# Two layers of attention and feed-forward on one core each: the tasks in new, written-out orders

### Which function is being tuned?

```python
h = _layernorm(x) * (1 + ca) + sa
x = x + ga * _L0_attn_ref(h, ...)      # 16 heads of 8, causal, with a linear bias
h = _layernorm(x) * (1 + cb) + sb
x = x + gb * _L0_ffn_ref(h, ...)       # RMS norm, router, 8 experts of 352, top 2
h = _layernorm(x) * (1 + ca) + sa      # sa ... gb: of the second layer from here
x = x + ga * _L1_attn_ref(h, ...)      # layer norm, 8 heads of 16, full attention
h = _layernorm(x) * (1 + cb) + sb
x = x + gb * _L1_ffn_ref(h, ...)       # inputs and weights rounded to 4-bit blocks of 16

def fp4_linear(x, w):
    xq = fp4_quant_dequant(x)
    wq = fp4_quant_dequant(w)
    return jnp.einsum('bsk,nk->bsn', xq, wq)
```

### What does the change do?

Both lists of tasks are written out as text instead of being made by `tasks` and its helpers, and their order is new. MP waits for the last score tile alone instead of for each of them. A wrapper around each engine's handle, `Once`, remembers the highest value waited for on each semaphore and leaves out a wait for that value or a lower one. The instructions that compute are the same.

```diff
-        last = len(self.score_tiles) - 1
-        for s in range(self.tiles):
-            for n, tile in enumerate(self.score_tiles):
-                order.append(("S", s, *tile))
-                if n == 1 and s:
-                    order.append(("M", s - 1))
-                follow()
...
+class Once:
+
+    def __init__(self, engine):
+        self.engine, self.seen = engine, {}
+
+    def wait_ge(self, semaphore, value):
+        if self.seen.get(semaphore.name, 0) < value:
+            self.seen[semaphore.name] = value
+            self.engine.wait_ge(semaphore, value)
...
         if kind == "MP":
 
             s = k[0]
-            for tile in att.score_tiles:
-                self.slot("S", s, *tile).wait_read(dve)
+            self.slot("S", s, *att.score_tiles[-1]).wait_read(dve)
...
+FIRST_TASKS = listed("""
+    MC.0 HT.0 HT.1 KB.0 KB.1 QB.0 QB.1 K.0 KE.0.0 KE.0.1 KE.0.2 Q.0 KE.0.3 S.0.0.0 S.0.0.1 Q.1 HIGH.0 S.0.0.2 S.0.0.3
+    S.0.1.0 MOD.0 MOD.1 S.0.1.1 KE.1.0 K.1 S.0.1.2 KE.1.1 S.0.1.3 S.0.2.0 KE.1.2 KE.1.3 HIGH.1 S.0.2.1 S.0.2.2 S.0.2.3
+    LOW.0 MOD.2 MOD.3 HIGH.2 MP.0 LOW.1 HIGH.3 S.1.0.0 S.1.0.1 M.0 S.1.0.2 Q.2 T.0.0 T.1.0 S.1.0.3 V.0 LOW.2 T.2.0
...
+SECOND_TASKS = listed("""
+    HT.0 HT.1 KB.0 QB.0 KB.1 QB.1 K.0 Q.0 KE.0.0 S.0.0.0 S.0.0.1 K.1 S.0.1.0 KE.0.1 Q.1 S.0.1.1 KE.1.0 S.0.2.0 KE.1.1
+    S.0.2.1 S.0.3.0 S.0.3.1 MP.0 S.1.0.0 S.1.0.1 M.0 V.0 S.1.1.0 S.1.1.1 Q.2 T.0.0 T.1.0 K.2 KE.2.0 S.1.2.0 S.1.2.1
...
+    F1.1.9 F1.1.10 FQ.1.3 F1.1.11 F1.1.12 FQ.0.4 FQ.1.4 XT.1 FQ.0.5 FQ.1.5 FQ.0.6 GU.2 FQ.1.6 FQ.0.7 FQ.1.7 GV.2 GU.3
+    FQ.2.0 FQ.2.1 FQ.2.2 GV.3 FQ.2.3 TR.0 FQ.2.4 FQ.3.0 FQ.3.1 TR.1 FQ.3.2 FQ.2.5 DN.0 FQ.3.3 FQ.3.4 FQ.2.6 FQ.2.7
+    TR.2 FQ.3.5 FQ.3.6 FQ.3.7 X.0 TR.3 DF.1 DN.1 X.1
+""")
...
-    first = lambda att: [("K", 0), ("KE", 0, 0), ("Q", 0)] + [("KE", 0, i) for i in range(1, att.per)]
-
-    between = {
-        (0, 2): [("MOD", 0)], (0, 3): [("Q", 1)], (0, 4): [("MOD", 1)], (0, 5): [("K", 1)],
-        (0, 7): [("MOD", 2)], (0, 11): [("MOD", 3)], (1, 3): [("V", 0)]}
-    for n in range(4):
-        between.setdefault((0, 6 + n), []).append(("KE", 1, n))
-    for e in range(EH):
-        between.setdefault((0, 9 + e) if e < 3 else (1, 0), []).append(("HIGH", e))
-        between.setdefault((1, 0), []).append(("LOW", e))
...
-    c_tasks = L1.tasks(turned + halves + first(L1) + [("K", 1)],
-                       {(0, 1): [("KE", 1, 0), ("KE", 1, 1)], (0, 2): [("Q", 1)], (0, 4): [("V", 0)]})
...
-    c_tasks += [*one[:4], ("GV", 3), ("TR", 0), one[4], ("TR", 1), *two[:3], one[5], *two[3:5], *one[6:], ("DN", 0),
-                ("X", 0), ("TR", 2), ("DF", 1), *two[5:], ("TR", 3), ("DN", 1), ("X", 1)]
+    a_tasks, c_tasks = FIRST_TASKS, SECOND_TASKS
...
         @block.vector
         def _(dve):
+            dve = Once(dve)
```

More of the change, by code:

```diff
@@ L219, in wait, with dma_start @@
         engine.wait_ge(semaphore, value)
+class Once:
[5 more added lines that the diff above has]
+            self.engine.wait_ge(semaphore, value)
+    def dma_start(self, dst, src):
+        return self.engine.dma_start(dst, src)
 def wait_all(engine, waits):
@@ L1419, in sync, with listed @@
         sp.wait_ge(self.sem["stored"], 16 * (TB // self.HB))
+def listed(text):
+    return [tuple(int(part) if part.isdigit() else part for part in word.split(".")) for word in text.split()]
+FIRST_TASKS = listed("""
+    MC.0 HT.0 HT.1 KB.0 KB.1 QB.0 QB.1 K.0 KE.0.0 KE.0.1 KE.0.2 Q.0 KE.0.3 S.0.0.0 S.0.0.1 Q.1 HIGH.0 S.0.0.2 S.0.0.3
+    S.0.1.0 MOD.0 MOD.1 S.0.1.1 KE.1.0 K.1 S.0.1.2 KE.1.1 S.0.1.3 S.0.2.0 KE.1.2 KE.1.3 HIGH.1 S.0.2.1 S.0.2.2 S.0.2.3
+    LOW.0 MOD.2 MOD.3 HIGH.2 MP.0 LOW.1 HIGH.3 S.1.0.0 S.1.0.1 M.0 S.1.0.2 Q.2 T.0.0 T.1.0 S.1.0.3 V.0 LOW.2 T.2.0
+    S.1.1.0 S.1.1.1 T.3.0 K.2 KE.2.0 T.0.1 T.1.1 S.1.1.2 LOW.3 KE.2.1 S.1.1.3 KE.2.2 T.2.1 T.3.1 S.1.2.0 PV.0.0
+    S.1.2.1 KE.2.3 T.0.2 S.1.2.2 T.1.2 S.1.2.3 T.2.2 MP.1 S.2.0.0 T.3.2 PV.0.1 S.2.0.1 M.1 PV.0.2 PV.0.3 HIGHP.4
+    S.2.0.2 HIGHP.5 LOW.4 T.4.0 Q.3 S.2.0.3 T.5.0 S.2.1.0 LOW.5 T.6.0 K.3 T.7.0 S.2.1.1 KE.3.0 HIGHP.6 KE.3.1 S.2.1.2
+    LOW.6 W3H.0 S.2.1.3 T.4.1 T.5.1 S.2.2.0 KE.3.2 OT.0 PV.1.0 KE.3.3 T.6.1 S.2.2.1 T.7.1 S.2.2.2 S.2.2.3 T.4.2 T.5.2
+    T.6.2 MP.2 S.3.0.0 T.7.2 S.3.0.1 S.3.0.2 HIGHP.7 LOW.7 M.2 PV.1.1 PV.1.2 PV.1.3 S.3.0.3 T.8.0 T.9.0 W3H.1 S.3.1.0
+    S.3.1.1 OT.1 T.10.0 S.3.1.2 T.11.0 S.3.1.3 W3L.0 S.3.2.0 W3H.2 T.8.1 T.9.1 S.3.2.1 T.10.1 W3H.3 S.3.2.2 T.11.1
+    PV.2.0 T.8.2 T.9.2 S.3.2.3 MP.3 W3L.1 T.10.2 T.11.2 M.3 T.12.0 T.13.0 GATES.0 T.14.0 T.15.0 T.12.1 PV.2.1 T.13.1
+    T.14.1 PV.2.2 PV.2.3 T.15.1 WO.0 T.12.2 T.13.2 T.14.2 OT.2 T.15.2 PV.3.0 PV.3.1 PV.3.2 PV.3.3 W3L.2 OT.3.0 OT.3.1
+    W3L.3 P1.0 P1.1 P2.0 P2.1
@@ new lines @@
+""")
+SECOND_TASKS = listed("""
+    HT.0 HT.1 KB.0 QB.0 KB.1 QB.1 K.0 Q.0 KE.0.0 S.0.0.0 S.0.0.1 K.1 S.0.1.0 KE.0.1 Q.1 S.0.1.1 KE.1.0 S.0.2.0 KE.1.1
+    S.0.2.1 S.0.3.0 S.0.3.1 MP.0 S.1.0.0 S.1.0.1 M.0 V.0 S.1.1.0 S.1.1.1 Q.2 T.0.0 T.1.0 K.2 KE.2.0 S.1.2.0 S.1.2.1
+    S.1.3.0 S.1.3.1 MP.1 KE.2.1 T.0.1 T.1.1 T.0.2 S.2.0.0 T.1.2 M.1 S.2.0.1 T.0.3 T.1.3 Q.3 S.2.1.0 S.2.1.1 T.2.0
+    T.3.0 S.2.2.0 K.3 KE.3.0 S.2.2.1 T.2.1 T.3.1 KE.3.1 S.2.3.0 S.2.3.1 MP.2 PV.0.0 PV.0.1 T.2.2 T.3.2 S.3.0.0 S.3.0.1
+    M.2 T.2.3 S.3.1.0 S.3.1.1 T.3.3 PV.0.2 S.3.2.0 S.3.2.1 T.4.0 T.5.0 PV.0.3 T.4.1 S.3.3.0 T.5.1 S.3.3.1 OT.0 T.4.2
+    T.5.2 MP.3 F1.0.0 M.3 F1.0.1 F1.0.2 F1.0.3 F1.0.4 F1.0.5 F1.0.6 F1.0.7 T.4.3 T.5.3 T.6.0 T.7.0 T.6.1 T.7.1 T.6.2
+    F1.0.8 T.7.2 PV.1.0 F1.0.9 F1.0.10 PV.1.1 F1.0.11 T.6.3 F1.0.12 T.7.3 PV.1.2 PV.1.3 XT.0 OT.1 GU.0 F1.1.0 F1.1.1
+    F1.1.2 GV.0 F1.1.3 GU.1 GV.1 F1.1.4 FQ.0.0 F1.1.5 F1.1.6 FQ.1.0 F1.1.7 FQ.0.1 F1.1.8 FQ.1.1 FQ.0.2 FQ.1.2 FQ.0.3
+    F1.1.9 F1.1.10 FQ.1.3 F1.1.11 F1.1.12 FQ.0.4 FQ.1.4 XT.1 FQ.0.5 FQ.1.5 FQ.0.6 GU.2 FQ.1.6 FQ.0.7 FQ.1.7 GV.2 GU.3
+    FQ.2.0 FQ.2.1 FQ.2.2 GV.3 FQ.2.3 TR.0 FQ.2.4 FQ.3.0 FQ.3.1 TR.1 FQ.3.2 FQ.2.5 DN.0 FQ.3.3 FQ.3.4 FQ.2.6 FQ.2.7
+    TR.2 FQ.3.5 FQ.3.6 FQ.3.7 X.0 TR.3 DF.1 DN.1 X.1
@@ L1422, in adaln_two_layers @@
+""")
 def adaln_two_layers(nc, i, out):
     L0, L1 = Attention("a", 16, True), Attention("c", 8, False)
-    turned = [("HT", 0), ("HT", 1)]
-    halves = [(kind, half) for kind in ("KB", "QB") for half in range(len(HALVES))]
-    first = lambda att: [("K", 0), ("KE", 0, 0), ("Q", 0)] + [("KE", 0, i) for i in range(1, att.per)]
-    between = {
-        (0, 2): [("MOD", 0)], (0, 3): [("Q", 1)], (0, 4): [("MOD", 1)], (0, 5): [("K", 1)],
-        (0, 7): [("MOD", 2)], (0, 11): [("MOD", 3)], (1, 3): [("V", 0)]}
@@ L1431, in adaln_two_layers @@
-    for n in range(4):
-        between.setdefault((0, 6 + n), []).append(("KE", 1, n))
-    for e in range(EH):
-        between.setdefault((0, 9 + e) if e < 3 else (1, 0), []).append(("HIGH", e))
-        between.setdefault((1, 0), []).append(("LOW", e))
-    a_tasks = L0.tasks([("MC", 0)] + turned + halves + first(L0), between)
-    split = {(3, 2): [("HIGHP", 4), ("LOW", 4), ("HIGHP", 5), ("LOW", 5)], (7, 0): [("HIGHP", 6), ("LOW", 6), ("W3H", 0)],
-             (7, 2): [("HIGHP", 7), ("LOW", 7), ("W3H", 1)], (11, 0): [("W3H", 2)], (11, 1): [("W3L", 0)], (11, 2): [("W3L", 1), ("W3H", 3)]}
@@ L1439, in adaln_two_layers @@
[L1439 to L1444, removed]
-    c_tasks = L1.tasks(turned + halves + first(L1) + [("K", 1)],
-                       {(0, 1): [("KE", 1, 0), ("KE", 1, 1)], (0, 2): [("Q", 1)], (0, 4): [("V", 0)]})
-    norm = [[("F1", k, n) for n in range(Fp4Phase.NORM + Quantizer.STEPS)] for k in range(2)]
@@ L1610, in _ @@
         def _(sp):
+            sp = Once(sp)
             sp.dma_start(X[:, :, :], i["x"].rearrange("(t p) d -> p t d", p=P)).then_inc(loaded["x"], 16)
@@ L1650, in _ @@
         def _(pool):
+            pool = Once(pool)
             def zeros(n, phase):
@@ L1831, in _ @@
         def _(act):
+            act = Once(act)
             def high(act, e):
@@ L1870, in _ @@
         def _(pe):
+            pe = Once(pe)
             for kind, *k in a_tasks:
```

### What did one profiled run look like?

The page is one execution under the profiler, slowest core; times in us unless marked ns, Lnnn a source line. Parts: engine busy times, 40 slices in busy tenths (PEclk is TensorE's granted clock), DMA queues, the critical chain, the costliest instruction groups (busy, mean ns, idle before and its releaser), DMA issues.

```text
span 218.1 us, 3267 instructions; the slowest of 8 cores (215.7 to 218.1 us)
## 1 busy us (share of the span) xinstructions
PE 197.3 (90%) x982; PEld 118.6 (54%) x982; DVE 155.9 (71%) x456; ACT 115.5 (53%) x225; POOL 85.2 (39%) x100
## 2 busy tenths in 40 slices
PE   7999789989988889999999998977989999998773
PEld 2545466456645437776677684444546445263453
DVE  0558877658776576899699854955988666459892
ACT  2664987585765534545535354056098575451340
POOL 8100483976567344778799942310000001001000
PEclk9999999999999999999999999999999998899799
DMA  4699920000000054056990000000000000000001
GB/s 112 136 240 315 301 66 0 3 0 0 2 5 0 3 106 138 3 100 109 239 225 5 0 0 3 0 2 0 2 0 3 0 0 0 3 0 0 0 7 46
DMA packets 9087, 11.85 MB, mean 54 GB/s; under 512 B 2839, under 2 KB 5847, under 8 KB 9070
## 3 DMA queue, kind: packets, MB, share of 16 engines
q1 hardware_dynamic: 8350, 10.85, 20.2%
q10 hardware_dynamic: 720, 0.79, 1.4%
HBM read 11.35 MB, written 0.28 MB: 53 GB/s over the span
## 4 chain that ended last, share of the span: by engine, by line
PE 63%; DVE 16%; ACT 12%; issue 4%; DMA 2%; POOL 1%; ACTq 0%; DVEq 0%
PE banks L904 11%; PE banks L545 9%; PE banks L564 8%; PE banks L527 6%; PE banks L943 4%; PE banks L509 4%; ACT a_pt L642 3%; PE banks L258 3%; DMA X<-in_x 2%; ACT a_head_keys L629 2%; PE banks L580 2%; PE banks L1305 2%; ACT c_pt L642 1%; PE banks L531 1%; PE banks L1887 1%
## 5 line engine op out<-in xcount | busy, mean ns | idle before, releaser
L258 PE MATMUL banks<-zeros_bf 128*128 128x512 bf16 x138 | 36.6, 399 | 1.4 <-POOL zeros_bf L1691 1.4
L704 DVE CUSTOM_DVE_ANT_0 last_weights<-banks,mask 128x256 bf16<-128x256 f32 (+2 forms) x64 | 28.3, 488 | 9.8 <-PE banks L527 9.3
L642 ACT ACTIVATE a_pt<-banks 128x384 f32<-128x384 f32 (+1 forms) x48 | 23.5, 533 | 4.8 <-PE banks L545 4.3
L707 DVE TENSOR_REDUCE c_negmax<-banks 128x1 f32<-128x512 f32 x32 | 20.6, 684 | 5.3 <-PE banks L527 5.3
L258 PEld LDWEIGHTS banks<-zeros_bf 128*128 128x128 bf16 x138 | 13.6, 102 | 17.5 <-issue 5.6
L306 POOL TENSOR_TENSOR f_rstd<-f_mv,power 128x2 f32<-128x2 f32 x2 | 1.5, 727 | 53.3 <-DVE f_mv L292 53.3
L642 ACT ACTIVATE c_pt<-banks 128x512 f32<-128x512 f32 x32 | 17.7, 600 | 7.7 <-PE banks L545 7.2
L545 PE MATMUL banks<-qs,a_head_keys 128*128 128x256 f32 (+2 forms) x64 | 18.3, 349 | 2.8 <-ACT a_pt L642 1.7
L1688 POOL TENSOR_TENSOR w_low<-w_raw,w_high 128x704 fp32r<-128x704 f32 x8 | 13.4, 1698 | 17.3 <-DVE maxparts L719 17.0
L527 PE MATMUL banks<-a_head_keys,qs 128*128 128x256 f32 (+2 forms) x64 | 19.8, 363 | 0.2 <-issue 0.2
L904 PE MATMUL banks<-moe_y_high,w_high 128*128 128x512 f32 x44 | 18.5, 421 | 0.2
(11 more groups left out here) (247 smaller groups left out, 410.0 us busy)
## 6 DMA issues: line engine op xcount, KB each, us to landing
moe_rows<-moe_share_dram SPq DMA_DIRECT2D x8, 256.0 KB, 9.3
w_raw<-in_W1T SPq DMA_DIRECT2D x2, 704.0 KB, 11.5
w_raw<-in_W2T SPq DMA_DIRECT2D x2, 704.0 KB, 14.9
moe_rows<-moe_share_dram SPq DMA_DIRECT2D x4, 192.0 KB, 8.2
w_raw<-in_W3P SPq DMA_DIRECT2D x1, 704.0 KB, 16.1
w_single<-in_W3S SPq DMA_DIRECT2D x1, 704.0 KB, 17.1
wv_wide<-in_Wv SPq DMA_DIRECT2D x1, 512.0 KB, 5.0
moe_rows<-moe_share_dram SPq DMA_DIRECT2D x4, 128.0 KB, 10.1
```

The source lines that it names most:

```text
L258: self.nc.tensor.matmul(bank[:, 0:n], self.zeros[:, 0:P], self.zeros[:, 0:n], start=True, stop=True)
L642: nc.scalar.activation(sh["pt"][:, g % 2, h % 4, start:start + width], self.transposed_bank(n)[0][:, 0:width], ACT.Exp)\
L704: last = nc.vector.tensor_tensor_reduce(sums, bank[:, c:c + keys], sh["mask"][:, S - keys:S], 1.0, LOWEST, ALU.add, ALU.max, top)
L707: last = nc.vector.tensor_reduce(top, bank[:, c:c + keys], AX.X, ALU.max)
```

### How long did it take before?

| what | value |
|---|---|
| time, median of 3 runs | 220.96 us (220.73 to 220.98) |
| time of the profiled execution | 219.86 us |
| its span on the slowest core (core 3) | 218.1 us |
| spans of the eight cores | 215.7 to 218.1 us |
| PE, DVE, ACT, POOL busy | 90%, 71%, 53%, 39% of the span |
| chain that ended last | PE 63%, DVE 16%, ACT 12%, issue 4%, DMA 2% |
| dummy matmuls (L258) | 36.6 us of PE's 197.3 busy |

### What did the forecast say?

With no arithmetic removed, it priced the places where an engine is idle or a wait ends last. The sum was 220.96 + 2.5 - 1.5 - 0.5 - 0.8 - 1.0 = 219.7 us, range 216.5 to 222.5.

### Did it help?

The edit saved 0.77% of the run time.

| what | before | after |
|---|---|---|
| time, median of 20 runs each | 220.89 us | 219.64 us |
| ratio | | 0.9923, 95% interval 0.9902 to 0.9943 |
| lowest run | 220.34 us | 217.11 us |
| spans by core, profiled execution | 215.7 to 218.1 us | 210.3 to 220.1 us |
| instructions of the slowest core | 3267 | 2997 |

The kernel is 0.8% faster. More telling is the spread: the cores of the kernel before lie within 2.4 us of each other, those of the kernel after within 9.8 us. The profiled execution is one of the slower ones (221.87 us), so I compare its cores with each other. The first view is the list of cores (span, mean granted TensorE clock).

What follows compares the result with a forecast made beforehand.

Steps and rivals of the forecast that it cites:

- ScalarE is in order, so the next copies wait, K.1 waits for a bank, and the scores wait behind it: Start of the first attention: HIGH.0 waits for weights, holding MOD.0, MOD.1, K.1 and the scores; first maxima later than 24.20 us.
- The loss: Start of the first attention: HIGH.0, right behind Q.1 on ScalarE, waits for weights landing about 21.9 us; put at 2.5 us.
- the refund: First attention, after the stall: HIGH's work is then already done, which gives back a part; no separate size given.
- The term for the middle: Rest of the new orders between, where TensorE is 90 to 96% busy: a gain of perhaps 1 us, a guess.
- The start of the second attention: K.1 behind the first scores, V's eviction behind the first maxima: maxima up to 1.8 us sooner, counted as 1.5.
- The end: X.0 (0.41 us) moves behind the last quantizer steps and one step moves into a wait: 0.5 us gained in all.
- The waits: The gap of 0.23 us ahead of each pair of maxima shrinks in eight places: 0.8 us gained.
- The way to the other side: HIGH.0's stall costs its full 4 us where weights land last, the middle gives nothing: about 222.2 us; slower by over 0.2%: 0.32.

### Why was the prediction right in its sum and wrong in two of its terms?

The forecast was 219.7 us against 220.96, as a sum of one loss and four gains; measured were 219.64 against 220.89. The sum held by luck, because two errors cancelled: a loss that was put at 2.5 us and was 5.7, and gains that were put at 3.8 us and were 7.0. By times, the gains are 1.2 us for the waits left out, 2.3 for the new order of the second attention and the last layer, and 3.5 for the new order of the first attention without the stall.

**The main cause.** The change gains 7.0 us, and two early tasks in it give 5.7 back. With the first two splits of the expert weights (HIGH.0 and HIGH.1) moved late on ScalarE and nothing else changed, the new kernel took 213.90 us (ratio 0.9689, interval 0.9667 to 0.9711) instead of 219.64. HIGH.0 stands where its data are not there yet: ScalarE waited 0.4 to 6.8 us by core, and the slowest core, with 6.78 us, had its first maxima (the row maxima of its first tile of scores) at 30.89 us, where a core that waited 0.69 us had them at 24.26. That HIGH.0 stands early is enough by itself for a loss of this size: moved early in the old kernel, it cost 5.0 us (225.90 against 220.92). How the 5.7 us divide between the two splits in the new order is open; with HIGH.0 alone two places later it took 217.71 us, 1.9 less.

**The step "ScalarE is in order, so the next copies wait, K.1 waits for a bank, and the scores wait behind it" was right.** With HIGH.0 two places later, behind the copy that frees that bank, the first maxima came at 23.89 us on a core that still waited 2.21 us. The Trainium skill, page "PSUM — Partial Sum Buffer", section "Engine vs sequencer instructions", calls ScalarE's queue strictly first in, first out. The trace agrees: copies whose matmuls had ended by 18.7 us began at 24.95, right behind the instruction that waited 6.78 us.

**Its size was wrong.** The loss was put at 2.5 us (at most 4, for which no row stood: 21.9 less 19.2 is 2.7), and it was 5.7. Four things were off.

First, the beginning of the wait. It was counted from 19.2 us, the end of the queries' copy in the old order, where that copy stood behind MOD.0's. In the new order it ended at 17.5 us on the slowest core, and ScalarE came to HIGH.0 at 17.2 to 18.2 us by core.

Second, the landing. The 14.4 us were the latest of the eight cores (11.1 to 14.4) in one execution of the old kernel; in the new kernel's profiled execution the same load took 10.9 to 16.8 us. On the slowest core the wait was therefore 6.8 us and not 2.7: 1.7 us from the earlier beginning and 2.4 from the later landing.

Third, TensorE's clock. In the old kernel with HIGH.0 early, where TensorE stood idle for 2.75 us behind the load, its granted clock then fell to 0.62 and 0.74 in two windows of 8 us, that is to 1.2 GHz for much of them, and the tile after the delayed one took 14.55 us instead of 12.34. In the new kernel that tile took 13.38 us on the slowest core, with a granted clock of 0.70 in the window 28 to 36 us, and 11.69 on the two cores whose clock stayed at 1.00. With dummy matmuls in the old kernel's wait the clock stayed at 1.00, and its time with HIGH.0 early fell from 225.90 to 223.90 us, with waits of up to 2.7 us still there. That is a net gain: the dummy matmuls put off the first maxima by some 2.6 us even on a core that did not wait (26.75 against 24.17). The Trainium skill, page "TensorE: Matmul & The Clock Gate", section "HAM oscillation — how this bites in real kernels", tells of a kernel in which waits for loads drop the clock, so that the next piece of work starts at the low one; the windows here agree (0.62 and 0.74).

Fourth, the refund. I counted it as given back that HIGH's work is then already done. With the two splits late the first maxima came at 23.22 to 24.19 us, as in the old kernel (23.54 to 24.20), so that work had not been in their way. Behind them the refund is small: the second tile's maxima came 11.69 us after the first with the splits early and the clock at 1.00, and 11.93 with them late, 0.24 us.

**The term for the middle was wrong by more.** The rest of the new orders was put at 1 us, "a guess", because TensorE was 90 to 96% busy there. On cores at full clock the first attention shrank by 2.3 us between its first and its fourth tile's maxima and by 1.1 behind them, and the second attention behind its first maxima by 1.5 us net (it lost 1.4 up to the fourth tile's maxima and gained 2.9 behind them): 4.9 us. In the old kernel TensorE was busy for 41.2 of the 46 us from 30 to 76, dummy matmuls included, which leaves 4.8 us idle. ScalarE's rows show one place: in the tile that shrank most, by 2.0 us, it was idle for 1.73 us ahead of the queries' copy, and the new order puts an exponential there. That this move is what shortened the tile is argued from the rows; no run made it alone, and for the 2.9 us no single move was looked for.

**The start of the second attention was right.** Moving K.1 behind the first scores and V behind the first maxima was put at 1.5 us; that stage went from 20.13 to 18.68 us on cores at full clock.

**The end was right in its main part.** It was put at 0.5 us; the last layer went from 19.85 to 19.15, that is 0.7. Of the 0.41 us of the add that moved, 0.15 reached the end (from the last product of the hidden values to the end of the last add 8.01 us before and 7.86 after), since the last 12 matmuls now stand together behind the last transposition and take 1.75 us; most of the gain lies ahead of that product, among the interleaved quantizer steps.

**The waits.** Eight gaps of 0.2 us ahead of the maxima's packing were counted at half, 0.8 us. The old order with only the repeated waits left out took 219.73 us against 220.92, 1.2 us less (ratio 0.9954, 0.9938 to 0.9969). By stages at full clock 0.6 us of it lay behind the first maxima, and only 0.07 of that between the first and the fourth tile's maxima of the first attention, where three of the gaps are. What lies ahead of the first maxima cannot be told from the 0.7 to 1.0 us by which cores of one kernel differ there. So the term was near, but the gaps it was counted from were not where the gain came up; which of the dropped waits brought it was not separated.

**The way to the other side** was given as 222.2 us if the stall cost its full 4 us and the middle gave nothing. The stall cost more than that; the middle saved the forecast. Of the two misses, neither shows in the total: only the run with the two splits moved late made them visible.

### What carries over to other kernels?

A task that needs a load stands behind everything that does not, on the engine that would wait: look up the load's landing on every core and in more than one execution (here the latest was 14.4 us in one and 16.8 in another), take the beginning of the wait from the new order, and follow each bank that this engine gives back, since every one of them is a way for the wait to reach TensorE. A wait of TensorE of about two microseconds (here 1.72 and 2.75) is priced with what its clock does afterwards, not by its length alone. After a reordering that moves the total little, look at the spread over the cores: 210.3 to 220.1 us, where it had been 215.7 to 218.1, was the first sign of a loss that only some cores pay and that hides a gain.

### What did the runs show of the hardware?

The same 704 KB load, issued at 7.5 to 8.3 us by identical programs, took 10.9 to 16.8 us on the eight cores of one execution.

In the last layer of the kernel before, core 0 and core 3 both waited about 1.7 us ahead of the same transposition, and afterwards the same matmuls ran at 0.76 us a pair on core 0 and at 1.38 on core 3, whose mean clock was 0.983 instead of 0.997. Core 3 had also had a low stretch shortly before (0.63 from 184 to 188 us). The spans of those cores differ by 2.3 us (215.8 and 218.1). A wait of one length was followed by either clock level.

The same holds for far shorter waits. In the new kernel ScalarE waited 0.67 us for the load on core 3 and 0.69 on core 4, and TensorE behind it 0.52 and 0.53. The next four matmuls of the modulation vectors, first core 3, then core 4:

```profile
23.12 2.87 PE L1819 MATMUL banks<-a_pt,csilu 128*128 128x384 f32 x4
```

```profile
22.90 1.50 PE L1819 MATMUL banks<-a_pt,csilu 128*128 128x384 f32 x4
```

On core 3 the granted clock was 0.50 from 24 to 26 us, on core 4 it stayed at 1.00, and the second tile's maxima came 13.32 us behind the first on core 3 and 11.69 on core 4. The new kernel with the two splits moved late had no such drop at that place on any core, but still has slower cores (208.3 us at 1.000, 210.7 at 0.984); what decides it was not tried.
